# A graph network's edges in tiles of 128 instead of 125

## The diff under test

A tile holds 128 edges. 195 tiles are full, and the 196th has 40 edges in partitions 0 to 39; its other 88 places are filled with zeros, their destination is moved to spare rows of their own, and their message is multiplied by zero in the last group. There are 49 groups. Since 49 is odd, buffers of the second convolution start with the other parity (`flip`). The spans of `[P, 4 * P]` tiles go from 500 to 512 elements.

```diff
-P = 125
+P = 128
-ECOL = E // P
+FULL = E // P
+LEFT = E - FULL * P
+ECOL = FULL + 1
...
-        def halves(eng, dst_ap, src_ap, done):
-            eng.dma_start(dst_ap[0:KA], src_ap[0:KA]).then_inc(done, 16)
-            eng.dma_start(dst_ap[KA:P], src_ap[KA:P]).then_inc(done, 16)
+        def load_edges(eng, tile, per_edge, done):
+            eng.dma_start(tile[:, 0:FULL], per_edge[0:P * FULL].rearrange("(p t) k -> p t k", p=P)).then_inc(done, 16)
+            eng.wait_ge(S["pads_zero"], 3)
+            eng.dma_start(tile[0:LEFT, FULL], per_edge[P * FULL:E]).then_inc(done, 16)
...
+            g.iota(pad_i[:, :], pattern=[[P, 2]], base=FIRST_SPARE + 4 * P, channel_multiplier=1)\
+                .then_inc(S["pads_ready"], 1)
+            g.affine_select(out=is_pad[:, :], in_=is_pad[:, :], compare_op=ALU.is_ge, fill=0.0, base=-LEFT,
+                            pattern=[[0, 1]], channel_multiplier=1).then_inc(S["pads_ready"], 1)
...
             def c_gather(i, t, e):
                 n, k = t // GT, t % GT
                 c = i * EG + n
-                if k == 0 and e == 0 and n >= 2:
-                    pool.wait_ge(S[f"c_rows{n % 2}"], 128 * ((i * EG + n) // 2))
+                if k == 0 and e == 0 and c >= 2:
+                    pool.wait_ge(S[f"c_rows{c % 2}"], 128 * (c // 2))
...
+            v.memset(end_i[:, :, FULL:ECOL], 0).then_inc(S["pads_zero"], 1)
+            v.memset(ew_s[:, FULL:ECOL], 0.0).then_inc(S["pads_zero"], 1)
+            v.memset(at_s[:, FULL:ECOL, :], 0.0).then_inc(S["pads_zero"], 1)
...
-            v.tensor_copy(end_f[:, :, :], end_i[:, :, :]).then_inc(S["edges_ready"], 1)
+            dve.wait_ge(S["pads_ready"], 3)
+            step(v.tensor_copy(end_f[:, :, :], end_i[:, :, :]))
+            step(v.tensor_copy(pad_f[:, :], pad_i[:, :]))
+            v.scalar_tensor_tensor(out=end_f[:, :, FULL], in0=pad_f[:, :], scalar=is_pad[:, 0:1],
+                                   in1=end_f[:, :, FULL], op0=ALU.mult, op1=ALU.add).then_inc(S["edges_ready"], 1)
...
-                    v.tensor_tensor(out=msg[:, b], in0=dve_e[:, 2], in1=dve_e[:, 1], op=ALU.mult)\
-                        .then_inc(S["c_msg"], 1)
+                    if isinstance(n, int) and n == EG - 1:
+                        back(v.tensor_tensor(out=msg[:, b], in0=dve_e[:, 2], in1=dve_e[:, 1], op=ALU.mult))
+                        v.tensor_scalar(out=msg[:, b, GT - 1, :], in0=msg[:, b, GT - 1, :], scalar1=is_edge[:, 0:1],
+                                        scalar2=None, op0=ALU.mult).then_inc(S["c_msg"], 1)
+                    else:
+                        v.tensor_tensor(out=msg[:, b], in0=dve_e[:, 2], in1=dve_e[:, 1], op=ALU.mult)\
+                            .then_inc(S["c_msg"], 1)
```

More of the change, by code:

```diff
@@ L53 @@
 FIRST_LAST = 36
-KA, KB = 112, P - 112
 ZC = 26
@@ L143, in __call__, with by_pairs, one_behind @@
         self.eng.wait_ge(self.sem, self.start + self.count)
-def by_pairs(eng, total, body, ahead=1, first=2):
+def by_pairs(eng, total, body, ahead=1, first=2, flip=0):
     for g in range(first):
-        body(g, g % 2)
+        body(g, (g + flip) % 2)
     end = 2 * ((total - ahead) // 2)
     with eng.Fori(first // 2, end // 2) as h:
-        body(2 * h, 0)
-        body(2 * h + 1, 1)
+        body(2 * h, flip)
+        body(2 * h + 1, 1 - flip)
     for g in range(end, total):
-        body(g, g % 2)
-def one_behind(eng, total, front, back):
+        body(g, (g + flip) % 2)
+def one_behind(eng, total, front, back, flip):
     def body(g, parity):
@@ L164, in body @@
             back(g - 1, 1 - parity)
-    by_pairs(eng, total, body, first=4)
-    back(total - 1, (total - 1) % 2)
+    by_pairs(eng, total, body, first=4, flip=flip)
+    back(total - 1, (total - 1 + flip) % 2)
 def gnn_kernel(nc, x, src, dst, attr, ew, mlp, conv, out, y_tab, x1_tab, agg_tab):
@@ L188, in gnn_kernel @@
         spare_i = sb("spare_i", [P, 2, GT], I32)
+        pad_i = sb("pad_i", [P, 2], I32)
+        pad_f = sb("pad_f", [P, 2])
+        is_pad = sb("is_pad", [P, 1])
+        is_edge = sb("is_edge", [P, 1])
         wide = sb("wide", [128, BW])
@@ L278, in gnn_kernel @@
         psum = [ctx.enter_context(nc.psum_tensor(f"bank{k}", [128, 512], F32)) for k in range(8)]
-        names = """act_step pool_passed w_zero edges_ready w_ready consts iota_done loads_ends loads_edges loads_g loads_w zero_tile
+        names = """act_step pool_passed w_zero edges_ready pads_zero pads_ready w_ready consts iota_done loads_ends loads_edges loads_g loads_w zero_tile
             agg_clear dve_step
@@ L332, in gnn_kernel @@
         N_ZERO = 16 * ZC
-        SETUP_POOL = 5
+        SETUP_POOL = 7
         N_LOADS_W = 1 + LAYERS * 3
@@ L349, in _ @@
             for e, v in ((0, dst), (1, src)):
-                halves(sp, end_i[0:P, e, :], v.rearrange("(p t) -> p t", p=P), S["loads_ends"])
+                load_edges(sp, end_i[:, e, :].unsqueeze(2), v.unsqueeze(1), S["loads_ends"])
             for m in range(3):
@@ L360, in _ @@
                     load_w(shift[h * D:(h + 1) * D, l:l + 1], mlp[f"be{l + 1}"].unsqueeze(1))
-            halves(sp, ew_s[0:P, :], ew.rearrange("(p t) -> p t", p=P), S["loads_edges"])
-            halves(sp, at_s[0:P, :, :], attr.rearrange("(p t) k -> p t k", p=P), S["loads_edges"])
+            load_edges(sp, ew_s[:, :].unsqueeze(2), ew.unsqueeze(1), S["loads_edges"])
+            load_edges(sp, at_s[:, :, :], attr, S["loads_edges"])
             def load_conv(dst_ap, src_ap):
@@ L437, in _ @@
                     for n in range(2):
-                        sp.wait_ge(S[f"c_kept{n}"], 8 * EG)
+                        sp.wait_ge(S[f"c_kept{n}"], 16 * ((EG + 1 - n) // 2))
                     for n in range(2):
@@ L503, in _ @@
             g.memset(e_at[:, :, :, :], 1.0).then_inc(S["consts"], 1)
+            g.memset(is_pad[:, :], 1.0).then_inc(S["consts"], 1)
+            g.memset(is_edge[:, :], 1.0).then_inc(S["consts"], 1)
             pool.wait_ge(S["consts"], SETUP_POOL)
@@ L510, in _ @@
                 .then_inc(S["iota_done"], 1)
+            g.iota(pad_i[:, :], pattern=[[P, 2]], base=FIRST_SPARE + 4 * P, channel_multiplier=1)\
+                .then_inc(S["pads_ready"], 1)
+            g.affine_select(out=is_pad[:, :], in_=is_pad[:, :], compare_op=ALU.is_ge, fill=0.0, base=-LEFT,
+                            pattern=[[0, 1]], channel_multiplier=1).then_inc(S["pads_ready"], 1)
+            g.affine_select(out=is_edge[:, :], in_=is_edge[:, :], compare_op=ALU.is_gt, fill=0.0, base=LEFT,
+                            pattern=[[0, 1]], channel_multiplier=-1).then_inc(S["pads_ready"], 1)
             def waits(*pairs):
@@ L609, in c_gather @@
                     in_offset=bass.IndirectOffsetOnAxis(ap=end_i[:, e, t:t + 1], axis=0),
-                    compute_op=ALU.bypass).then_inc(S[f"c_rows{n % 2}"], 16)
+                    compute_op=ALU.bypass).then_inc(S[f"c_rows{c % 2}"], 16)
             def c_scatter(i, t):
@@ L614, in c_scatter @@
                     out=agg_tab[i][:, :], out_offset=bass.IndirectOffsetOnAxis(ap=to_i[:, 0, t:t + 1], axis=0),
-                    in_=vals[:, t // GT % 2, t % GT, 0, :], in_offset=None, compute_op=ALU.add)\
+                    in_=vals[:, (i * EG + t // GT) % 2, t % GT, 0, :], in_offset=None, compute_op=ALU.add)\
                     .then_inc(S["c_scattered"], 16)
@@ L850, in _, with c_front @@
             for i in range(2):
-                base = i * EG
+                base, flip = i * EG, i * EG % 2
                 if i:
                     dve.wait_ge(S["bn_done"], 1)
-                def c_front(n, b, i=i, base=base):
+                def c_front(n, b, i=i, base=base, flip=flip):
                     step.begin(n)
@@ L859, in c_front @@
                     st = tiny[:, b]
-                    dve.wait_ge(S[f"c_rows{b}"], i * EG * 64 + (n - b) * 64 + 128)
+                    dve.wait_ge(S[f"c_rows{b}"], (c - b) * 64 + 128)
                     ends = cols(area[0:P, bass.ds(n * W, W)])
@@ L893, in c_front @@
                         dve.wait_ge(S["c_xc"], c + 1)
-                        dve.wait_ge(S[f"c_h{b}"], (n - b) * 8 + 16)
-                        step(v.tensor_tensor(out=sq[:, b], in0=xc[:, b], in1=h_in[:, b], op=ALU.add))
+                        hb = b ^ flip
+                        dve.wait_ge(S[f"c_h{hb}"], (n - hb) * 8 + 16)
+                        step(v.tensor_tensor(out=sq[:, b], in0=xc[:, b], in1=h_in[:, hb], op=ALU.add))
                         wait(dve, S["c_ht"], c - 1)
@@ L938, in r_front, with c_back_and_unit @@
                         .then_inc(S["r_h"], 1)
-                def c_back_and_unit(n, b, c_back=c_back):
+                def c_back_and_unit(n, b, c_back=c_back, flip=flip):
                     c_back(n, b)
@@ L944, in c_back_and_unit @@
                             offset_row(0)
-                        r_front(n, b)
-                one_behind(dve, EG, c_front, c_back_and_unit if i else c_back)
+                        r_front(n, b ^ flip)
```

(27 more changed lines are left out.)

## The computation

```python
edge_index = jnp.stack([src, dst])
h = jnp.maximum(_layernorm(x), 0.0)
# message passing, then four dense layers
mi = segment_sum(ew * h[src], dst); mo = segment_sum(ew * h[dst], src)
h = concatenate([mi, mo, h], axis=1)
for W, b, g, be in four_layers:
    h = tanh(layer_norm(h @ W + b, g, be))
x = x + h
h = jnp.maximum(_layernorm(x), 0.0)
# two convolutions, each with a normalization over all nodes
for conv in (1, 2):
    z = concatenate([h[dst], h[src], edge_attr], axis=-1)
    m = sigmoid(z @ Wf + bf) * softplus(z @ Ws + bs)
    agg = segment_sum(m, dst)
    h = relu((agg - mean(agg)) * rsqrt(var(agg) + eps) * gamma + beta + h)
x = x + h
```

## Where the time went without the edit

| | |
|---|---|
| time, median of 3 runs | 5115.02 us (5110.26 to 5116.1) |
| profiled execution, its own time | 5118.35 us |
| profiled execution, span | 5116.6 us |
| granted TensorE clock, mean | 0.723 |
| GpSimd busy | 3489.1 us (68%) |
| TensorE matmul busy | 2982.7 us (58%) |
| VectorE busy | 2931.7 us (57%) |
| ScalarE busy | 1515.4 us (30%) |

### Profiler output for the unedited kernel

One profiled execution on the slowest core, in us unless ns is written; L12 is line 12 of the kernel. 1 busy time (PEld: TensorE's weight loads), 2 busy tenths in 40 slices (PEclk: granted clock), 3 DMA queues, 4 the chain that ended last, 5 costly groups with the idle time before them and its releaser, 6 DMA issues. The chain is left out here.

```text
span 5116.6 us, 52369 instructions
## 1 busy us (share of the span) xinstructions
PE 2982.7 (58%) x14690; PEld 2003.3 (39%) x14690; DVE 2931.7 (57%) x5819; ACT 1515.4 (30%) x2671; POOL 3489.1 (68%) x3212
## 2 busy tenths in 40 slices
PE   5764333333332888888444444444666666656699
PEld 4542222222221666666333333333533333333533
DVE  8986555555552766676444444433376666666254
ACT  4531111111111666666222222222233333323200
POOL 8878888888885333333588888877778788877300
PEclk8876666666666999999655555555867677766799
DMA  5532222222223444443122222212634344444589
GB/s 163 200 101 16 16 17 16 16 16 16 16 16 84 150 161 156 158 156 141 42 31 31 30 31 30 31 27 29 241 96 106 94 103 103 103 128 125 203 368 391
DMA packets 477466, 506.76 MB, mean 99 GB/s; under 512 B 391664, under 2 KB 392164, under 8 KB 443544
## 3 DMA queue, kind: packets, MB, share of 16 engines
q1 hardware_dynamic: 86128, 437.91, 23.1%
q0 software_dynamic: 390400, 67.21, 13.4%
q10 hardware_dynamic: 808, 0.17, 0.0%
HBM read 308.34 MB, written 193.70 MB: 98 GB/s over the span
## 5 line engine op out<-in xcount | busy, mean ns | idle before, releaser
L613 POOL DMA_INDIRECT agg_tab<-v_buf,to_i x400 | 839.7, 2099 | 230.1 <-issue 159.6
L529 POOL DMA_INDIRECT y_tab<-v_buf,to_i x400 | 807.6, 2019 | 151.0 <-issue 141.2
L1259 PE MATMUL bank<-blk,e_buf 125*64 125x500 f32 x800 | 289.5, 890 | 760.6 <-DVE e_buf L767 760.6
L1023 ACT ACTIVATE v_buf<-bank 125x256 f32<-125x256 f32 (+1 forms) x300 | 135.8, 454 | 1766.5 <-DMA agg_tab<-v_buf,to_i 1087.3
L523 POOL DMA_INDIRECT area<-in_x,end_i x400 | 535.8, 1340 | 127.6 <-issue 121.8
L606 POOL DMA_INDIRECT area<-agg_tab,end_i x400 | 512.5, 1281 | 124.5 <-issue 119.5
L606 POOL DMA_INDIRECT area<-x_tab,end_i x400 | 493.5, 1234 | 134.9 <-issue 115.9
L1259 PEld LDWEIGHTS bank<-blk,e_buf 125*64 125x64 f32 x800 | 89.0, 204 | 925.2 <-issue 847.0
L785 DVE TENSOR_REDUCE m_stat<-area 128x8 f32<-128x512 f32 x400 | 266.5, 682 | 307.2 <-ACT area L1091 297.2
L1343 PE MATMUL bank<-ident,e_at 125*12 125x125 f32 x100 | 36.8, 368 | 664.0 <-ACT v_buf L1023 664.0
L564 POOL TENSOR_SCALAR m_stat<-m_stat 128x32 f32<-128x32 f32 (+1 forms) x400 | 95.4, 238 | 465.5 <-DVE m_stat L785 398.1
(11 more groups left out here) (185 smaller groups left out, 6941.7 us busy)
## 6 DMA issues: line engine op xcount, KB each, us to landing
agg_tab<-wide SPq DMA_DIRECT2D x52, 992.0 KB, 12.0
area<-y_tab SPq DMA_DIRECT2D x48, 1024.0 KB, 8.4
y_tab<-wide SPq DMA_DIRECT2D x24, 1024.0 KB
area<-in_x SPq DMA_DIRECT2D x24, 1024.0 KB, 8.2
x_tab<-area SPq DMA_DIRECT2D x24, 1024.0 KB, 3.8
blk<-agg_tab SPq DMA_DIRECT2D x24, 1024.0 KB, 8.1
blk<-x_tab SPq DMA_DIRECT2D x48, 512.0 KB, 3.7
blk<-agg_tab SPq DMA_DIRECT2D x48, 512.0 KB, 4.7
```

The costliest lines, as they stand in the source:

```text
L529: g.indirect_dma_start(out=y_tab[:, :], out_offset=bass.IndirectOffsetOnAxis(ap=to_i[:, e, t:t + 1], axis=0), in_=vals[:, t // GT % 2, t % ...
L613: g.indirect_dma_start(out=agg_tab[i][:, :], out_offset=bass.IndirectOffsetOnAxis(ap=to_i[:, 0, t:t + 1], axis=0), in_=vals[:, t // GT % 2 ...
L1023: return a.activation(o, i_, ACT.Copy)
L1259: last = t_.matmul(psum[2 + h][e * D:(e + 1) * D, 0:4 * P], hw[:, b, 2 * h + k, 1 - e, :], a_same[h][:, 2 * e + k, :], start=k == 0, stop= ...
```

## Expected

GpSimd's issuing of indirect transfers was taken to set the pace. Four tiles fewer saved 32 us in the aggregation and 44 in the convolutions, 76 us, taken as 72 after small costs: 5043 us, between 5020 and 5085.

## Timing with the edit

Faster: a run takes 12.6% less time than it did.

The kernel after takes 4469.74 us (median of 4 runs, 4464.99 to 4474.32); the kernel before took 5114.52 us in the same session. The ratio is 0.874, with a 95% interval of 0.8726 to 0.8754: 645 us less, nine times the forecast saving. The profiled execution spans 4465.0 us.

A forecast was written before the change was run, and what follows sets the result against it.

The forecast's parts named there:

- the forecast saving: Whole kernel: 72 us taken as the likeliest saving, from four tiles fewer, giving 5043 us.
- the queue's total of packets: Indirect-transfer queue before: 390,400 packets for 1,200 gathers and 800 scatters, guessed as 144 and 272 each.
- the only other price it considered: GpSimd's transfers: 0.98 of them at 1.024 the cost each, adding about 11 us to 3189 us.
- The part forecast from the count of transfers: Four tiles fewer: about 32 us in the aggregation, 44 us in both convolutions; likeliest saving 72 us.
- the forecast's sum: Fewer gathers and scatters at unchanged cost, with issue gaps: 32 us aggregation, 44 us both convolutions, 76 us together.
- The costs put against the saving: A few us: three more clears, a dependent second load before the first gather, one more last-group multiplication, unshrinking other-engine work.
- The way forecast to the other side: GpSimd's transfers cost by rows, about 11 us more, wider VectorE operations as much again; near 5135 us; slower 0.06.

## Afterwards

### Why the prediction was wrong

The prediction forecast 5043 us, between 5020 and 5085; the kernel took 4469.74 us. The direction was right and the size was far off.

**The main cause of the measured outcome is the cost of one indirect transfer, which fell because it carries 128 rows instead of 125.** On average over the stages a gather went from 1.28 to 1.06 us and a scatter from 2.06 to 1.65 us. With the transfers alone widened to 128 rows, and tiles, groups and all other work as before, the kernel took 4548.38 us beside 5108.48, 560 us less; with the tiles changed and the transfers kept at 125 rows it took 5020.35 us, 88 us less. The two come to 648 us beside the 645 of the whole change.

**Why 128 is cheaper than 125.** Two kernels, in which each block of 28 tiles had transfers of another count of rows, tried twelve counts. They showed that the duration goes by the rows of one share, when the rows are cut into as many equal shares as their largest divisor up to 16: 8 rows to a share (128) took 0.94 us a gather and 1.58 a scatter, 25 (125 rows in five shares) 1.20 and 2.00 us, 61 (122 in two) 1.70 and 2.93, 127 (one share) 2.57 and 4.71. The Trainium skill's page "DMA: Bandwidth & Descriptors" states this divisor in its section "Why a DMA increments its semaphore by 16 and not by 1": the transfer runs on "the largest k ≤ 16 that divides both of those dim sizes". The durations agree with it at every count tried; on how many engines a transfer ran, no row here shows. Ten of the twelve counts lie between 117 and 128, so the durations alone hardly tell the rows of a share from the number of shares. The packets in the queue of these transfers do: with s rows to a share, 16 x (s + 1) packets to a scatter, and 16 x (1 + s/16, with s/16 rounded up) to a gather, meet the totals of all six kernels exactly. A price for each packet does not explain the durations: from 8 to 127 rows a share, a gather takes 1.6 us more for 112 packets more, a scatter 3.1 us more for 1,904 (the packets at 127 rows are worked out from the form that meets the totals). Why GpSimd's own issue time grows with the share was not tried and stays open.

**The step that failed** is the assumption that a transfer of 128 rows costs what one of 125 does. The forecast leaned for it on the queue's total of packets, cut by a guess into 144 to a gather and 272 to a scatter, as if 125 rows were filled up to 128. A total cut into two unknowns holds many pairs of whole numbers. A window with gathers alone stood in the same trace (20 to 280 us: 7,215 packets for 151 gathers) and would have shown about 48 packets to each; the runs gave 48 and 416 with 125 rows, 32 and 144 with 128. Nor did the range allow for it: the only other price it considered was one that grows with the rows.

**What held.** GpSimd's issuing was the limit of the three stages with indirect transfers, the aggregation and the two convolutions: its transfers took 652 us less (3189.1 to 2537.3), its idle time ahead of them stayed (768.1 and 764.3 us), and the span fell by 652 us. The part forecast from the count of transfers, 72 us, came out near, at 88, but not by the forecast's sum alone. In the run with the tiles changed and 125 rows to a transfer, GpSimd's transfers were busy for 71 us less, and its waits for earlier scatters ahead of the convolutions' scatters fell from 70.5 to 34.3 us, which the forecast did not have; against that, the run cleared a buffer for 21.0 us at its start. The costs put against the saving did stay small: the first gather starts at 4.43 us instead of 4.45, in spite of the added clears and loads, and the stages without transfers took 855.5 and 318.3 us before and 857.1 and 317.4 us after. The way forecast to the other side, that cost grows with rows and wider VectorE operations hold GpSimd up, did not appear; 128 rows cost less than 125.

**What was given back.** In the node pass, the first stage, the 200 gathers issued ahead now end at 302 us instead of 346, but the first scatter must wait for the table that this pass fills and for the first group's values from ScalarE, and starts at 348.4 us instead of 356.2; GpSimd waits there for 46.8 us, where it was idle for 9.8 before. In the second convolution VectorE (685 of 907 us) and TensorE (681) are now as busy as GpSimd (679); with 173 us of issue gaps and 55 us of waits for its own scatters GpSimd still sets the pace there.

### What to carry to other kernels

Where an engine's issuing of indirect transfers sets the pace, look at the count of rows in one transfer: what counted here is its largest divisor up to 16, and padding 125 rows to 128 took 560 us off 5108 with the same number of transfers. Before a change to the size of a transfer is priced as "the same each", look for a window of the trace in which one kind runs alone, and allow for a price that changes in either direction. A fast first phase is worth only what the phase after it can take.

### What the runs showed of the hardware that was not expected

- A transfer of fewer rows can be much dearer: 127 rows took 2.57 us a gather and 4.71 us a scatter, 128 rows 0.94 and 1.58, and 64 rows 0.94 and 1.42, all in one run.
- With the cheaper issue a scatter also lands sooner: the aggregation's scatters took 4.1 us (median) from issue to landing with 125 rows and 3.2 us with 128.
- The packets of a scatter fell from 416 to 144 and of a gather from 48 to 32 with three rows more; the numbers come from totals that they meet exactly in four kernels. With s rows to a share, 16 x (s + 1) for a scatter and 16 x (1 + s/16, with s/16 rounded up) for a gather meet the totals of the two kernels with mixed counts as well (450,688 and 360,192).
